# Keys and graph weights in one block, weights sent ahead, six banks for the latents, comparisons interleaved

### Which function is being tuned?

```python
x = x + xattn0(ctx, layernorm(x))   # point graph attention
x = x + attn0(layernorm(x)); x = x + ffn0(layernorm(x))
x = x + xattn1(layernorm(x), ctx)   # cross attention
x = x + attn1(layernorm(x)); x = x + ffn1(layernorm(x))

# xattn0: keys = [morton(q), morton(qt), hilbert(q), hilbert(qt)]
#   q = clip(floor((c - cmin) * 1023 / (cmax - cmin + 1e-6)), 0, 1023)
#   sorted_idx = argsort of each key; windows of k = 10 neighbours
scores = einsum('bihd,bjhd->bhij', qh, qh) / sqrt(32)
out = einsum('bhij,bjhd->bihd', softmax(scores), qh)
g1 = out @ W_lin.T + b_lin          # twice, with different weights
h1 = lrelu(instance_norm(einsum('oc,bnkc->bonk', W_conv1, g1)))
feats1 = h1.max(axis=-1)

# xattn1: 32 query heads, 8 key/value heads of 128, hidden 512
q = rms_norm((latents @ Wq).heads, q_norm_w)
k = rms_norm((kv @ Wk).heads, k_norm_w)   # kv = [context, latents]
probs = softmax(einsum('bhgqd,bhkd->bhgqk', q, k) / sqrt(128))
out = einsum('bhgqk,bhkd->bhgqd', probs, kv @ Wv) @ Wo
```

### What was edited?

The keys and the graph weights share one block: the weights' inputs are loaded at its start, and their arithmetic is called at the two places where VectorE waits for memory. Sixteen loads of the coordinates become one, and 32 stores of the keys two. The first weights of the latents, with those for keys and values, are issued where the first layer's result is added, the first output weights at the start of the attention. The latents' products take six banks in turn and their roots four buffers; the output weights are split by quarters. The comparisons lie around the values and the attention in twos. Some buffers now share memory.

```diff
-def curve_keys(nc, g, d):
+def keys_and_weights(nc, g, d, w):
+
 
 
     B, N8, NC8 = LAT, 8, DIM // 8
+    room, scratch, at = flat(w.perm).bitcast(F32), flat(w.values), [0]
...
-        def sb(name, shape, dt):
-            return st.enter_context(nc.sbuf_tensor(name, shape, dt))
...
+        co, fl, gt = (sb(B, [3, DIM], F32) for _ in range(3))
+        qi = sb(B, [3, DIM], I32)
+        tab = sb(LAT * METHODS, [RK_ROWS, 4, DIM], BF16, start=0)
+        rows = sb(LAT * METHODS, [2, DIM], I32)
+        digit = sb(LAT * METHODS, [5, DIM], I32)
...
+        zeroed = (w.x16, w.apart, w.raw, w.sorted, w.centre, w.centre16, w.full)
         with nc.Block() as block:
             @block.sync
             def _(sp):
-                sp.dma_start(co[:, :, :], d.coords).then_inc(s.loaded, 16)
-                sp.dma_start(nidx[:, :], d.nidx).then_inc(s.loaded, 16)
+                sp.dma_start(co, d.coords).then_inc(s.loaded, 16)
+                sp.dma_start(nidx, d.nidx).then_inc(s.loaded, 16)
+                for l in range(2):
+                    sp.dma_start(lin[l], d.all[f"lin{l}"]).then_inc(s.given, 16)
+                    sp.dma_start(conv[l], d.all[f"conv{l}"]).then_inc(s.given, 16)
+                    sp.dma_start(bias[l], d.all[f"lbias{l}"]).then_inc(s.given, 16)
+                sp.dma_start(w.w3a[:, :, :], d.w3a).then_inc(s.given, 16)
+                sp.dma_start(w.w3b[:, :, :], d.w3b).then_inc(s.given, 16)
+                sp.dma_start(w.quarters[:, :], d.quarters).then_inc(s.given, 16)
+                sp.dma_start(w.w3c[:, :, :], d.w3c).then_inc(s.given, 16)
                 sp.wait_ge(s.quantised, 1)
-                sp.dma_start(d.q_scratch, qi[:, :, :]).then_inc(s.stored, 16)
+                sp.dma_start(d.q_scratch.rearrange("c b n -> b c n"), qi).then_inc(s.stored, 16)
                 sp.wait_ge(s.stored, 16)
-                for b in range(B):
-                    sp.dma_start(q[b * N8:(b + 1) * N8, :, :],
-                                 d.q_scratch[b].rearrange("c (a n) -> a c n", a=N8)).then_inc(s.reloaded, 16)
+                sp.dma_start(q, d.q_scratch.rearrange("c b (a n) -> (b a) c n", a=N8)).then_inc(s.reloaded, 16)
                 sp.wait_ge(s.keyed, 1)
-                for b in range(B):
-                    sp.dma_start(d.keys_hi[b].rearrange("m (a n) -> a m n", a=N8),
-                                 KH[b * N8:(b + 1) * N8, :, :]).then_inc(s.written, 16)
-                    sp.dma_start(d.keys_lo[b].rearrange("m (a n) -> a m n", a=N8),
-                                 KL[b * N8:(b + 1) * N8, :, :]).then_inc(s.written, 16)
-                sp.wait_ge(s.written, 32 * B)
-                sp.dma_start(rows[:, 0, :], d.keys_hi.rearrange("b m n -> (b m) n")).then_inc(s.back, 16)
-                sp.dma_start(rows[:, 1, :], d.keys_lo.rearrange("b m n -> (b m) n")).then_inc(s.back, 16)
+                sp.dma_start(d.keys_hi.rearrange("m b (a n) -> (b a) m n", a=N8), KH).then_inc(s.written, 16)
+                sp.dma_start(d.keys_lo.rearrange("m b (a n) -> (b a) m n", a=N8), KL).then_inc(s.written, 16)
+                sp.wait_ge(s.written, 32)
+                sp.dma_start(rows[:, 0, :], d.keys_hi.rearrange("m b n -> (m b) n")).then_inc(s.back, 16)
+                sp.dma_start(rows[:, 1, :], d.keys_lo.rearrange("m b n -> (m b) n")).then_inc(s.back, 16)
                 sp.wait_ge(s.tabled, 1)
-                sp.dma_start(d.ranktab, tab[:, :, :, :].rearrange("p k t n -> p (k t n)").bitcast(F32)).then_inc(s.kept, 16)
+                sp.dma_start(d.ranktab, flat(tab).bitcast(F32)).then_inc(s.kept, 16)
                 sp.wait_ge(s.kept, 16)
 
             @block.gpsimd
             def _(pool):
+                for t in zeroed:
+                    pool.memset(flat(t), 0.0).then_inc(s.zeroed, 1)
+                pool.memset(w.half[:, :], -0.5)
+
+                pool.wait_ge(s.quantised, 1)
+                pool.wait_ge(s.stored, 16)
                 pool.memset(flat(tab), 1.0).then_inc(s.ones, 1)
+
+            @block.tensor
+            def _(pe):
+                pe.wait_ge(s.given, 16 * 10)
+                for l in range(2):
+                    for n in range(2 * HEADS):
+                        pe.matmul(g.ps[:, l, n * OUTS[l]:(n + 1) * OUTS[l]], lin[l][:, P * n:P * (n + 1)],
+                                  conv[l][:, 0:OUTS[l]], start=True, stop=True)
+                    ins = pe.matmul(g.ps[:, 2 + l, 0:1], conv[l], bias[l], start=True, stop=True)
+                ins.then_inc(s.multiplied, 1)
+                for l in range(2):
+                    pe.wait_ge(s.largest, l + 1)
+                    pe.transpose(g.ps[0:1, 4, 0:P], w.scale[:, l:l + 1], g.ident[:, :]).then_inc(s.turned, 1)
+                    pe.wait_ge(s.range, l + 1)
+                    pe.matmul(g.ps[:, 5, 0:1], ones, w.top[:, :], start=True, stop=True).then_inc(s.spread, 1)
...
+                def spread_weights(l):
+                    o, products = OUTS[l], [g.ps[:, l, half * HEADS * OUTS[l]:] for half in range(2)]
+                    link(dve.tensor_copy(w.bias[:, l:l + 1], g.ps[:, 2 + l, 0:1]))
+                    for product, whole in zip(products, (cf[l], nf[l])):
+                        link(dve.tensor_tensor(custom(whole, 0, [[NCH * o, HEADS], [o, NCH], [1, o]]),
+                                               custom(product, 0, [[o, HEADS], [0, NCH], [1, o]]),
+                                               custom(w.quarters[:, :], 0, [[0, HEADS], [1, NCH], [0, o]]), ALU.mult))
+                    whole, parts = cf[l], w.wcen[l]
+                    for p in range(3):
+                        link(dve.tensor_copy(flat(parts[:, p]), whole))
+                        if p < 2:
+                            link(dve.tensor_tensor(whole, whole, flat(parts[:, p]), ALU.subtract))
+                    whole = nf[l]
+                    link(dve.tensor_reduce(w.dev[:, 0, 0:1], whole, AX.X, ALU.max))
+                    link(dve.tensor_reduce(w.dev[:, 0, 1:2], whole, AX.X, ALU.min))
+                    link(dve.tensor_scalar(w.dev[:, 1, 1:2], w.dev[:, 0, 1:2], -1.0, 1e-30, ALU.mult, ALU.max))
+                    dve.tensor_tensor(w.scale[:, l:l + 1], w.dev[:, 0, 0:1], w.dev[:, 1, 1:2],
+                                      ALU.max).then_inc(s.largest, 1)
+
+                def scale_weights(l):
+                    whole, parts = nf[l], w.wnei[l]
+                    dve.wait_ge(s.turned, l + 1)
+                    dve.tensor_reduce(w.top[:, :], g.ps[0:1, 4, 0:P], AX.X, ALU.max).then_inc(s.range, 1)
+                    dve.wait_ge(s.spread, l + 1)
+                    link(dve.tensor_copy(w.scale[:, l:l + 1], g.ps[:, 5, 0:1]))
+                    link(dve.reciprocal(w.dev[:, 0, 0:1], w.scale[:, l:l + 1]))
+                    link(dve.tensor_scalar(whole, whole, w.dev[:, 0, 0:1], None, ALU.mult))
+                    link(dve.tensor_copy(flat(parts[:, 0]), whole))
+                    link(dve.tensor_tensor(flat(parts[:, 1]), whole, flat(parts[:, 0]), ALU.subtract))
...
+                link(dve.memset(ones, 1.0))
+                dve.wait_ge(s.multiplied, 1)
+                spread_weights(0)
+                scale_weights(0)
+                dve.wait_ge(s.reloaded, 16)
...
+                spread_weights(1)
                 dve.wait_ge(s.back, 32)
...
-def graph_weights(nc, g, d, w):
...
+                scale_weights(1)
                 dve.wait_ge(s.zeroed, len(zeroed))
...
-    rank_at = {0: range(0, 4), 4: range(4, 10), 5: range(10, UNITS)}
+    rank_at = {0: ((0, 1), (2, 3), ()), 4: ((4, 5), (6, 7), (8, 9)), 5: ((10, 11), (12, 13), (14, 15))}
...
+                take_signs(q, 0)
                 for n in range(len(pieces(q))):
                     keep_values(q, n)
-                if compares(r):
-                    for i in rank_at.get(k, ()):
-                        take_sign(group(r), i)
+                take_signs(q, 1)
...
+                    take_signs(step, 2)
...
                     scores(step)
+                    compare_some(r, k, 0)
                     values(step)
-                    if compares(r):
-                        for i in rank_at.get(k, ()):
-                            compare(r, i)
+                    compare_some(r, k, 1)
                 attention(step - 2)
+                if step < NQ:
+                    compare_some(r, k, 2)
...
                     sp.dma_start(y[:, t, :], d.xatt[t * P:(t + 1) * P, :]).then_inc(s.loaded, 16)
+                load_cross_weights(sp, d, w)
...
+DEEP = 4
...
+def load_cross_weights(sp, d, w):
+
+    early = w.early
+    for k, sem in ((0, early.q0), (1, early.q1)):
+        sp.dma_start(w.turns[:, k, :].rearrange("p (c n) -> p c n", c=NCH),
+                     d.wq[:, :, k * GROUP * P:(k + 1) * GROUP * P]).then_inc(sem, 16)
+    sp.dma_start(w.mean[:, :], d.mean128).then_inc(early.kw, 16)
+    sp.dma_start(w.nw[:, 0:2], d.qk_norm).then_inc(early.kw, 16)
+    sp.dma_start(w.wk[:, :, :], d.wk).then_inc(early.kvw, 16)
```

(191 more changed lines are left out.)

79 lines of the change are left out of this document (27 added, 52 removed).

### What does the profiler show before the change?

One profiled execution on the slowest core, in us unless ns is written; L12 is line 12 of the kernel. 1 busy time (PEld: TensorE's weight loads), 2 busy tenths in 40 slices (PEclk: granted clock), 3 DMA queues, 4 the chain that ended last, 5 costly groups with the idle time before them and its releaser, 6 DMA issues. The chain is left out here.

```text
span 3443.8 us, 96883 instructions
## 1 busy us (share of the span) xinstructions
PE 2780.6 (81%) x40096; PEld 1677.2 (49%) x40096; DVE 2401.7 (70%) x5131; ACT 1656.5 (48%) x3654; POOL 1591.3 (46%) x2040
## 2 busy tenths in 40 slices
PE   0168988888888988678846889999999999988556
PEld 0024566545655566556633335555555555543333
DVE  6557888878887788997844746777777777762452
ACT  0046666666666665456622435555555555541210
POOL 1028466856577465953301405555556555530000
PEclk9997789878887788888868899999999999999656
DMA  0101111111111111111102110000000000002000
GB/s 25 33 17 44 41 38 38 39 44 38 34 42 40 39 34 37 40 46 36 35 19 113 49 37 28 28 16 16 27 15 16 27 16 16 15 3 98 13 0 32
DMA packets 65324, 113.86 MB, mean 33 GB/s; under 512 B 21003, under 2 KB 28815, under 8 KB 61238
## 3 DMA queue, kind: packets, MB, share of 16 engines
q1 hardware_dynamic: 64886, 107.66, 11.1%
HBM read 50.08 MB, written 6.13 MB: 16 GB/s over the span
## 5 line engine op out<-in xcount | busy, mean ns | idle before, releaser
L706 POOL TENSOR_TENSOR a_x<-a_sorted,a_centre 128x240 f16<-128x240 f32 (+1 forms) x768 | 436.9, 598 | 441.3 <-PE ps L990 428.3
L801 ACT COPY a_values<-ps 128x512 f32<-128x512 f32 (+2 forms) x528 | 281.3, 574 | 243.7 <-PE ps L990 242.8
L990 PE MATMUL ps<-a_wnei,a_x 128*32 128x128 f16 (+1 forms) x11008 | 319.9, 269 | 63.8 <-ACT a_values L801 59.8
L1830 POOL TENSOR_SCALAR at_pr<-at_pr,at_sum 128x544 f32<-128x544 f32 x128 | 210.2, 1642 | 334.3 <-DVE at_sum L2029 334.3
L1007 PE MATMUL ps<-a_fullT,a_values 128*32 128x32 f32 (+1 forms) x11008 | 296.3, 231 | 73.7 <-DVE a_fullT L1112 69.9
L471 POOL TENSOR_SCALAR a_perm<-g_targets,a_rank 128x512 bf16<-128x512 f16 x224 | 353.2, 1585 | 0.1
L1007 PEld LDWEIGHTS ps<-a_fullT,a_values 128*32 128x32 f32 (+1 forms) x11008 | 275.2, 146 | 127.3 <-DVE a_fullT L1112 80.6
L990 PEld LDWEIGHTS ps<-a_wnei,a_x 128*32 128x32 f16 x11008 | 237.7, 107 | 110.4 <-ACT a_values L801 87.7
L818 ACT ACTIVATE a_full<-a_e,g_own 128x320 f32<-128x320 f32 (+1 forms) x576 | 266.5, 531 | 26.9 <-DVE a_e L1103 24.1
L1112 DVE STREAM_TRANSPOSE a_fullT<-a_full 128x1024 f32<-128x1024 f32 x192 | 217.8, 1134 | 27.4 <-ACT a_full L818 21.1
L1090 DVE TENSOR_REDUCE a_e<-ps 128x160 f32<-128x480 f32 (+1 forms) x352 | 211.2, 636 | 26.6 <-PE ps L973 23.2
(11 more groups left out here) (480 smaller groups left out, 7251.5 us busy)
## 6 DMA issues: line engine op xcount, KB each, us to landing
a_apart<-a_x SPq DMA_DIRECT2D x768, 64.0 KB, 2.0
g_xn<-in_ctxT SPq DMA_DIRECT2D x16, 1024.0 KB, 4.8
pl_wq<-in_wq SPq DMA_DIRECT2D x8, 1024.0 KB, 6.1
po_wo<-in_wo SPq DMA_DIRECT2D x8, 1024.0 KB, 4.9
e_wb<-in_e_wb SPq DMA_DIRECT2D x2, 1024.0 KB
ca_wk<-in_wk SPq DMA_DIRECT2D x1, 2048.0 KB, 11.6
ca_wv<-in_wv SPq DMA_DIRECT2D x1, 2048.0 KB, 17.1
scratch_v_lat<-pl_vout SPq DMA_DIRECT2D x8, 256.0 KB, 2.4
```

What stands on the lines that cost most here:

```text
L706: ins = pool.tensor_tensor(custom(x16, HD * U_MAX * h, [[HD, nu], [KNN, 3], [1, KNN]]), custom(window, F_COLS * h + at, [[3, nu], [1, 3], ...
L801: act.copy(w.values[:, q % 3, us[0] * cols:(us[-1] + 1) * cols], g.ps[:, 4 + i % 2, 0:len(us) * cols]).then_inc(s.vkept, 1)
L990: ins = pe.matmul(g.ps[HD * h:HD * (h + 1), 4 + i % 2, at:at + cols], w.x16[:, q % 2, h, u, :], w.wnei[l][:, part, h, :], start=(part == 0 ...
L1830: pool.tensor_scalar(t.pr[:, j % 2, :], t.pr[:, j % 2, :], t.sum[:, j % 2, 1:2], None, ALU.mult).then_inc(s.prob, 1)
```

### How long did it take before?

| what | value |
|---|---|
| median of 3 runs | 3447.2 us (3439.23 to 3448.38) |
| profiled execution | 3445.61 us, span 3443.8 us, granted clock 0.873 |
| PE busy | 2780.6 us (81%) |
| DVE busy | 2401.7 us (70%) |
| ACT busy | 1656.5 us (48%) |
| POOL busy | 1591.3 us (46%) |
| PE by 40ths of the span | 0168988888888988678846889999999999988556 |
| PEclk by 40ths | 9997789878887788888868899999999999999656 |

### Faster or slower?

Run time went down by 1.4%.

The changed kernel takes 3399.78 us (median; 3393.06 to 3403.72) against 3447.79 us before: the ratio is 0.9855, with a 95% interval from 0.9836 to 0.9874. It is faster by about 48 us, where 85 us were forecast; the time lies just above the range (3330 to 3393).

The account below looks back on a forecast made before the run. The prediction held that waits, not any single unit, bound the changed parts. Gains of 42 + 28 + 2 + 8 + 12, less 7 given back, made 85 us: predicted 3363 us, range 3330 to 3393.

Parts of the forecast that it names:

- The latents: 30 us forecast: Latents' stage: six banks bring heads from about 4.9 us to about 4.0, about 28 us over 32 heads; early weights save 2.
- the 4.0 forecast: Latents' heads: about 4.0 us a head expected with six banks, where TensorE needs about 3.6 at the full clock.
- 2 us were to be saved at the stage's start: Latents' stage: weights loaded early save 2 us at its start.
- The comparisons: 8 us forecast: Graph steps: TensorE idles 11.6 us behind the comparisons' signs; spreading them out was counted as 8 us gained.
- The forecast's case for a slower kernel: Graph steps: all 192 comparisons each expose their sign's 0.77 us, adding 148 us, ending about 3518 us; chance of slower 0.03.
- The keys: 42 us forecast: Keys and graph weights: weights' arithmetic fills VectorE's waits, so the ranks' loads start earlier than 188.30 us; 42 us taken.
- the chain without the allowance: Keys and graph weights: VectorE's arithmetic, waits and store sum to about 143 us, before allowing for GpSimd's 10.3 us memset.
- the 44 stated: Keys and graph weights: gain of about 44 us stated for the new chain, lowered to 42 for the memset beside VectorE.
- The output projection was forecast at 12 us: Output projection: early weights split by quarters remove about 10 us of TensorE's 11.4 us wait, and 2 us more at the tail.
- The 4 us for 6 MB queued ahead of the next stages: Stages before the latents: 6 MB queued ahead of the next stage's loads give back about 4 us.
- The 3 us for 1 MB of output weights: Attention: 1 MB queued ahead of the first context gives back about 3 us.

### Why the direction was right and the size wrong

The main cause of the measured 48 us is the joined block of keys and graph weights: put alone into the kernel before, it took 31.5 us off (ratio 0.9899, 0.9878 to 0.9920), and in the traces of the kernels before and after the ranks begin 35.0 us apart. The latents' stage gave 15.4 us, the output projection 8.9, and 5.9 went back in the stages between, 3.2 of them because the early weights stand in front. What the forecast of 85 us had too much lies mostly in three terms.

**The latents: 30 us forecast, 15.4 measured; this is the step that failed.** The forecast read 4.9 us a head from the spacing of weight loads over the first 16 heads, took it for all 32 query heads and put it down to three banks and the weight split between heads. In fact the heads later in the kernel before ran at 3.70 us (four from 1953.45 to 1968.25 us) and those of the keys at 3.45, with the same three banks, so the mean over the 32 heads was 4.18 us. The changed kernel runs them at 3.58 us, below the 4.0 forecast; it was the pace before, and its cause, that were wrong. The first heads were slow because GpSimd was splitting the key and value weights at the same time, and VectorE's operations beside it stretched. With that split done by ScalarE the kernel before needed 139.4 us for its heads (40, with those of the keys) instead of 155.6, the changed one 133.0 instead of 136.9. So contention cost the stage, from its first instruction to the attention's first load, 15.8 us before (197.9 against 182.1 us) and 7.4 us after (182.5 against 175.1). All that was changed in the stage is worth 7.0 us without contention. The other 8.4 of the 15.4 are contention that the changed kernel suffers less; that its deeper queue of banks rides over the stretched operations would explain it, but no run has the banks alone.

A smaller part of the same term went the wrong way: 2 us were to be saved at the stage's start by early weights, and the first scaled copy came 3.0 us later (22.1 us after the start against 19.1), because GpSimd's split then ran beside VectorE's first work. With the split on ScalarE it came after 18.6 us.

**The comparisons: 8 us forecast, none measured.** The forecast took most of the 11.6 us that TensorE waits for signs as gain. Spread out, it still idled 11.1 us there, 10.0 of them for signs; with the comparisons put back into bursts in the changed kernel, the time was 0.9838 (0.9821 to 0.9854) of the kernel before, against 0.9855 (0.9836 to 0.9874) with them spread, and the graph's steps averaged 1220.0 us with bursts and 1219.3 us without, over four traces each. Why the wait hardly fell stays open. The forecast's case for a slower kernel, every comparison exposing its sign ahead of the values, did not show either.

**The keys: 42 us forecast, 35.0 measured.** The mechanism held: both round trips through memory are covered, and the ranks' loads start right after the table's store. The term that was mis-sized is the memset of ones on GpSimd beside VectorE: two microseconds were set aside for it, and it held one cast for 10.00 us instead of 0.43. With the ones written by ScalarE, the ranks start at 143.6 us instead of 153.3, where the chain without the allowance had put them at 143 (which is 45 us before the old start, not the 44 stated), and the kernel took 0.9798 (0.9782 to 0.9815) of the time before. The trace of the kernel before showed the hold already: beside the same memset an operation of 16x3 elements took 4.00 us instead of 0.16 and ended at 31.23 us, 0.02 us after the memset.

The Trainium skill, "SBUF — State Buffer", Who interferes with whom, states that VectorE and GpSimd share one pair of ports, that VectorE's casts are among the operations that can take it, and that whichever of the two engines comes second then waits for the whole of the other's operation. The trace agrees for the cast: it starts 0.61 us after the memset and ends at 56.81 us, 0.28 us after the memset's end.

The same section says that a VectorE operation with two inputs in SBUF is held by GpSimd's reads but not by GpSimd's writes alone. The traces agree here too: a subtraction of 128x512, most of it beside the memset, kept its 0.69 us, one of 16x3 begun 6 us into the memset of the kernel before took 0.15, and subtractions of 128x512 beside the split of weights, which reads, took up to 2.50.

**What was right.** The output projection was forecast at 12 us and gave 8.9: TensorE's wait for its first weights fell from 11.4 to 3.6 us, not to about one, because the end of one stage and the start of the next still lie in it. The 4 us for 6 MB queued ahead of the next stages nearly came true: the second layer's constants were waited for 9.25 us instead of 6.25, and the stretch from the second to the third layer norm took 34.0 to 34.3 us in four traces with early loads and 30.9 to 31.1 in four without. The other 2.8 of the 5.9 us lie between the third and the fourth layer norm, where traces scatter with and without early loads. The 3 us for 1 MB of output weights ahead of the attention's first context did not appear; the attention took 1043.5 us against 1044.1.

Sending the latents' weights ahead gained nothing that shows: it cost 3.2 us in the second layer, and with the weights loaded late the latents' stage grew by only 3.0 us, because early key and value weights let GpSimd's split begin with VectorE's first work.

### What carries over to other kernels?

A cadence read from one stretch holds for that stretch: before it is multiplied, look at whether later repetitions run at the same pace and at what another engine does in the slow ones. When work is moved to fill an idle time of VectorE, or a load is moved forward, ask what GpSimd starts then. Here a memset of 10 us held VectorE for 9.6 us, more than the 8.9 us wait that it stood beside, and a split of some 50 us cost its stage 7.4 us; ScalarE did the fill, and a split of as many operations whose low halves were scaled copies, without stretching VectorE's. A wait of 11 us in a stage of 1200 us is not yet a gain, least of all when traces of that stage scatter by as much (1214.1 to 1226.3 us).

### What did the runs show of the hardware that was not expected?

One short VectorE cast (0.43 us alone) lasted nearly as long as a whole GpSimd memset (10.00 us of 10.33) with nothing in the wait lists to show it: the lost time stands as busy time, not as idle time. Among the 32 subtractions of the heads it shows as a longest time of 2502 ns beside a median of 693.

TensorE's granted clock after an idle time differed between traces: the experts' first 32 products, after 9.2 us of idle before and 10.0 after, ran at 0.75 of full speed before (5.37 us) and at 0.52 after (6.71 us), so near the 1.2 GHz level for longer. In the eight traces of this study they took 5.37 to 5.48 us three times and 6.71 to 6.95 us five times, after 9.0 to 10.0 us of idle, with early loads and without. So this part of the 5.9 us lost between the second and fourth layer norm, 1.3 us, is scatter and not the early loads; what sets it was not tried.
